# Narrow products of rounded halves in the last stage of a decoder kernel

## The edit

The full-precision copy `x_t` is gone. In all three layers the narrow product is made of three sums of rounded halves: the upper half of x with both halves of the narrow matrix, then the lower half of x with the upper half of the matrix. The lower half of x is taken straight from PSUM, and is made in layer 3 too. The narrow matrices get halves of their own: that of layer 1 once, those of layers 2 and 3 in each tile, by ScalarE and VectorE. The low-rank results are turned by a product with a rounded identity in place of a transpose. The filler heads are distributed a little differently, the same number in all. Hunks that only pass the new buffers on are left out.

```diff
@@ -155,13 +155,15 @@
             o_hi_done, o_split = sem("o_hi_done"), sem("o_split")
             o_hi = nc.alloc_sbuf_tensor_at("o_hi", [P, 2, CH, P], F32R, offset=place[0])
             place[0] += 2 * CH * P * 4
-            wr_a = after("wr_a", [P, DC, E + ER])
+            wr_a, wr_a_lo = after("wr_a", [P, DC, E + ER], "wr_a_lo")
             b1, b1_lo = after("b1", [ER, D], "b1_lo")
             bias = after("bias", [P, D])
             x1 = after("x1", [P, D])
 
             up2, up2_lo = after("up2", [2 * LOWS, D], "up2_lo")
-            down2 = after("down2", [P, TB, DC, R2])
+            down2, down2_lo = after("down2", [P, TB, DC, R2], "down2_lo")
+            ident_r = nc.alloc_sbuf_tensor_at("ident_r", [P, P], F32R, offset=place[0])
+            place[0] += P * 4
             assert place[0] <= v_start
             place = [v_start]
             w1, w1_lo = after("w1", [P, DC, D], "w1_lo")
...
...
@@ -1113,7 +1115,8 @@
 
         ends = [o_start(nc) + i * D * 4 for i in range(4)]
         x = nc.alloc_sbuf_tensor_at("x", [P, D], F32, offset=ends[0])
-        x_t = nc.alloc_sbuf_tensor_at("x_t", [P, DC, P], F32, offset=ends[1])
+        down2_hi = nc.alloc_sbuf_tensor_at("down2_hi", [P, TB, DC, R2], F32R, offset=ends[1])
+        down3_hi = nc.alloc_sbuf_tensor_at("down3_hi", [P, TB, DC, R3], F32R, offset=ends[1] + TB * DC * R2 * 4)
         xt_hi = nc.alloc_sbuf_tensor_at("xt_hi", [P, DC, P], F32R, offset=ends[2])
         xt_lo = nc.alloc_sbuf_tensor_at("xt_lo", [P, DC, P], F32R, offset=ends[3])
         low = sb("low", [P, ER])
@@ -1126,7 +1129,11 @@
         up2_hi = sb("up2_hi", [2 * LOWS, D], F32R)
         up3_hi = sb("up3_hi", [2 * LOWS, D], F32R)
         ups = ((up2, up2_hi, up2_lo), (up3, up3_hi, up3_lo))
+        wr_a_hi = sb("wr_a_hi", [P, DC, E + ER], F32R)
+        down3_at = nc.sbuf_base
         down3 = sb("down3", [P, TB, DC, R3])
+        down3_lo = nc.alloc_sbuf_tensor_at("down3_lo", [P, TB, DC, R3], F32R, offset=down3_at)
+        downs = ((down2, down2_hi, down2_lo), (down3, down3_hi, down3_lo))
         own2 = sb("own2", [P, TB, R2])
         own3 = sb("own3", [P, TB, R3])
         lang_i = sb("lang_i", [P, NT], I32)
@@ -1159,13 +1166,15 @@
         wo_hi_done, wo_split, wo_split_pool = sem("wo_hi_done"), sem("wo_split"), sem("wo_split_pool")
         chunk_done = sem("chunk_done")
         x1_done, x2_done, x2b_done, x3_done, x4_done = (sem(f"x{i}_done") for i in ("1", "2", "2b", "3", "4"))
-        x_turned, xt_out = sem("x_turned"), sem("xt_out")
+        x_turned = sem("x_turned")
         slim_done, low_done, low_turned, low_out = sem("slim_done"), sem("low_done"), sem("low_turned"), sem("low_out")
         wide_done = sem("wide_done")
         w_hi_done, w_lo_done = sem("fixed_hi_done"), sem("fixed_lo_done")
         up_hi_done, up_split = [sem("up2_hi_done"), sem("up3_hi_done")], [sem("up2_split"), sem("up3_split")]
+        down_hi_done, down_split = [sem("down2_hi_done"), sem("down3_hi_done")], [sem("down2_split"), sem("down3_split")]
         low_step = sem("low_step")
         xt_hi_done, xt_lo_done = sem("xt_hi_done"), sem("xt_lo_done")
+        ident_r_done = sem("ident_r_done")
         gate_step, gap_done, ratio_done, gates_done = sem("gate_step"), sem("gap_done"), sem("ratio_done"), sem("gates_done")
         down_in, up_in = [sem("down2_in"), sem("down3_in")], [sem("up2_in"), sem("up3_in")]
         out_stored = sem("out_stored")
@@ -1289,11 +1298,13 @@
                 nc.gpsimd.tensor_sub(up_lo[:, :], up[:, :], up_hi[:, :].bitcast(F32)).then_inc(up_split[i], 1)
 
             pool.wait_ge(w_hi_done, 1)
+            nc.gpsimd.tensor_sub(wr_a_lo[:, :, :], wr_a[:, :, :], wr_a_hi[:, :, :].bitcast(F32)).then_inc(w_lo_done, 1)
+            pool.wait_ge(w_hi_done, 2)
             for c in range(DC):
                 nc.gpsimd.tensor_sub(w1_lo[:, c], w1[:, c], w1_hi[:, c].bitcast(F32)).then_inc(w_lo_done, 1)
-            pool.wait_ge(w_hi_done, 2)
+            pool.wait_ge(w_hi_done, 3)
             nc.gpsimd.tensor_sub(b1_lo[:, :], b1[:, :], b1_hi[:, :].bitcast(F32)).then_inc(w_lo_done, 1)
-            pool.wait_ge(w_hi_done, 3)
+            pool.wait_ge(w_hi_done, 4)
             for c in range(DC):
                 nc.gpsimd.tensor_sub(w2_lo[:, c], w2[:, c], w2_hi[:, c].bitcast(F32)).then_inc(w_lo_done, 1)
             pool.wait_ge(w_small_in, 16 * 5)
@@ -1310,9 +1321,12 @@
 
             def x_turn_out(t, layer):
                 act.wait_ge(x_turned, t * LAYERS + layer + 1)
-                nc.scalar.activation(x_t[:, :, :].rearrange("p c n -> p (c n)"), turn[:, :], ACT.Copy).then_inc(xt_out, 1)
-                if layer < 2:
-                    nc.scalar.activation(xt_hi[:, :, :].rearrange("p c n -> p (c n)"), turn[:, :], ACT.Copy).then_inc(xt_hi_done, 1)
+                nc.scalar.activation(xt_hi[:, :, :].rearrange("p c n -> p (c n)"), turn[:, :], ACT.Copy).then_inc(xt_hi_done, 1)
+
+            def upper_down(t, i):
+                down, down_hi, _ = downs[i]
+                act.wait_ge(down_in[i], (t + 1) * 16 * TB)
+                nc.scalar.activation(down_hi[:, :, :, :], down[:, :, :, :], ACT.Copy).then_inc(down_hi_done[i], 1)
 
             def low_turn_out(t, layer):
                 n = 2 * low_width(layer)
@@ -1327,11 +1341,13 @@
 
             def chain(t, ahead, beyond):
                 x_turn_out(t, 0)
+                upper_down(t, 0)
                 upper_up(t, 0)
                 act.wait_ge(gap_done, t + 1)
                 nc.scalar.activation(ratio[:, :], gap[:, :], ACT.Exp).then_inc(ratio_done, 1)
                 low_turn_out(t, 0)
                 upper_up(t, 1)
+                upper_down(t, 1)
                 if ahead:
                     upper(t + 1, 2)
                 x_turn_out(t, 1)
@@ -1356,8 +1372,10 @@
             act.wait_ge(w_small_in, 16 * 5)
             for par in range(2):
                 act.wait_ge(o_stored[par], 16 * (B // 2))
+            nc.scalar.activation(wr_a_hi[:, :, :], wr_a[:, :, :], ACT.Copy).then_inc(w_hi_done, 1)
             nc.scalar.activation(w1_hi[:, :, :], w1[:, :, :], ACT.Copy).then_inc(w_hi_done, 1)
             upper(1, 0)
+            nc.scalar.activation(ident_r[:, :], ident[:, :], ACT.Copy).then_inc(ident_r_done, 1)
             nc.scalar.activation(b1_hi[:, :], b1[:, :], ACT.Copy).then_inc(w_hi_done, 1)
             nc.scalar.activation(w2_hi[:, :, :], w2[:, :, :], ACT.Copy).then_inc(w_hi_done, 1)
             upper(1, 1)
@@ -1373,9 +1391,16 @@
 
             def lower_x(t, layer):
 
-                dve.wait_ge(xt_hi_done, t * 2 + layer + 1)
-                nc.vector.tensor_tensor(xt_lo[:, :, :], x_t[:, :, :], xt_hi[:, :, :].bitcast(F32), ALU.subtract)\
+                dve.wait_ge(xt_hi_done, t * LAYERS + layer + 1)
+                nc.vector.tensor_tensor(xt_lo[:, :, :], turn[:, :].rearrange("p (c n) -> p c n", n=P),
+                                        xt_hi[:, :, :].bitcast(F32), ALU.subtract)\
                     .then_inc(xt_lo_done, 1)
+
+            def lower_down(t, i):
+                down, down_hi, down_lo = downs[i]
+                dve.wait_ge(down_hi_done[i], t + 1)
+                nc.vector.tensor_tensor(down_lo[:, :, :, :], down[:, :, :, :], down_hi[:, :, :, :].bitcast(F32), ALU.subtract)\
+                    .then_inc(down_split[i], 1)
 
             def halve_low(t, layer):
@@ -1409,6 +1434,7 @@
                 nc.vector.tensor_tensor(x1[:, :], projs[par][:, :], x1[:, :], ALU.add).then_inc(x1_done, 1)
                 if before:
                     result(t - 1)
+                lower_x(t, 0)
                 if ahead:
                     lower(t + 1, 1)
@@ -1421,7 +1447,6 @@
                 nc.vector.tensor_tensor(gap[:, :], top[:, 1:2], highest[:, :], ALU.subtract).then_inc(gap_done, 1)
                 link(nc.vector.max_index(top_i[:, :], top[:, :], logits[:, :]))
                 link(nc.vector.tensor_copy(top_f[:, :], top_i[:, :]))
-                lower_x(t, 0)
                 dve.wait_ge(ratio_done, t + 1)
                 link(nc.vector.tensor_scalar(denom[:, :], ratio[:, :], 1.0, 1.0 / MOE_SCALING, ALU.add, ALU.mult))
                 link(nc.vector.reciprocal(gate[:, 0:1], denom[:, :]))
@@ -1436,6 +1461,7 @@
                                         slim[:, E:E + ER].rearrange("p (e r) -> p e r", r=R1),
                                         gates[:, :].unsqueeze(2).broadcast_to([P, E, R1]), ALU.mult).then_inc(low_step, 1)
                 halve_low(t, 0)
+                lower_down(t, 0)
                 if ahead:
                     lower(t + 1, 2)
                 dve.wait_ge(wide_done, t * LAYERS + 1)
@@ -1447,11 +1473,13 @@
                 nc.vector.tensor_tensor(low[:, 0:LOWS], slim[:, 0:LOWS], own2[:, :, :].rearrange("p a r -> p (a r)"),
                                         ALU.mult).then_inc(low_step, 1)
                 halve_low(t, 1)
+                lower_down(t, 1)
                 if ahead:
                     lower(t + 1, 3)
```

(48 more changed lines are left out.)

## The computation

```python
# x: (64, 32, 512); adapters and the router's bias are picked by the sample's id
x = x + attention(x, Wq, Wk, Wv, Wo, ...)              # 32 query heads, 8 key heads, paged cache of 512 keys

base = jnp.einsum('btd,od->bto', x, W)                  # layer 1: mixture of 8 low-rank experts
logits = jnp.einsum('btd,ed->bte', x, Wr) + bias[:, None, :]
topw, topi = jax.lax.top_k(logits, 2)
weights = jax.nn.softmax(topw, axis=-1)
gates = jnp.sum(jax.nn.one_hot(topi, E) * weights[..., None], axis=-2)
h = jnp.einsum('btd,erd->bter', x, A)
x = x + base + 2.0 * jnp.einsum('bter,bte,eor->bto', h, gates, B)

base_out = jnp.einsum('bti,oi->bto', x, W) + b          # layer 2: one of 32 adapters per sample
lora_h = jnp.einsum('bti,bir->btr', x, lora_As[adapter_mapping])
x = x + base_out + 2.0 * jnp.einsum('btr,bro->bto', lora_h, lora_Bs[adapter_mapping])

Bx = jnp.einsum('bni,bri->bnr', x, B[adapter_ids])      # layer 3: one of 64 adapters per sample
x = x + jnp.einsum('bnr,bor->bno', Bx, A[adapter_ids])
```

## Where the time went without the edit

| | |
|---|---|
| time, median of 3 runs | 2354.17 us (2353.62 to 2356.63) |
| the profiled execution's own time | 2350.98 us |
| its span in the profile | 2349.1 us |
| TensorE busy | 2317.4 us (99%) |
| VectorE busy | 1489.8 us (63%) |
| ScalarE busy | 1357.4 us (58%) |
| GpSimd busy | 509.1 us (22%) |

### Its profile

How to read it: one execution, slowest core, us unless ns; L and a number is a source line. 1 busy time by engine, 2 the same in 40 slices (tenths; PEclk the granted TensorE clock), 3 DMA queues, 4 the chain that set the end, 5 groups by cost and what they waited for, 6 DMA issues and landing times.

```text
span 2349.1 us, 48514 instructions
## 1 busy us (share of the span) xinstructions
PE 2317.4 (99%) x14320; PEld 1997.8 (85%) x14320; DVE 1489.8 (63%) x4154; ACT 1357.4 (58%) x4300; POOL 509.1 (22%) x538
## 2 busy tenths in 40 slices
PE   8999999998999999999999999999999999999998
PEld 6887777777898888899999999999998888888886
DVE  5899999983666666666666666666665344334333
ACT  4888888864666666666666666666665222222221
POOL 5211121211223333332222222222223111111101
PEclk9999999998999999999999999999999999999999
DMA  5344454448988989899999898999996333333331
GB/s 205 92 126 114 110 130 113 112 118 308 356 285 285 286 280 291 280 293 288 293 292 289 289 290 288 287 297 292 289 291 206 96 101 94 102 99 105 98 97 47
DMA packets 400358, 488.62 MB, mean 208 GB/s; under 512 B 63136, under 2 KB 334752, under 8 KB 397216
## 3 DMA queue, kind: packets, MB, share of 16 engines
q1 hardware_dynamic: 363296, 351.93, 49.0%
q0 software_dynamic: 36864, 134.23, 17.3%
HBM read 397.89 MB, written 88.08 MB: 207 GB/s over the span
## 4 chain that ended last, share of the span: by engine, by line
PE 71%; DVE 20%; issue 6%; SPq 1%; DMA 1%; DVEq 1%; ACT 0%; ACTq 0%
PE s_bank L1010 18%; PE o_bank L1022 16%; PE pt L1057 8%; DVE q_t L668 5%; PE proj L1509 5%; PE proj L1511 5%; PE proj L1510 5%; DVE q_t L684 5%; DVE part_s L659 4%; DVE probs L977 2%; PE o_bank L1038 2%; PE wide L1551 1%; PE wide L1556 1%; PE slim L1540 1%; PE wide L1552 1%
## 5 line engine op out<-in xcount | busy, mean ns | idle before, releaser
L977 DVE CUSTOM_DVE_ANT_0 probs<-s_bank,mask 128x544 f32<-128x544 f32 x512 | 370.9, 724 | 437.1 <-PE s_bank L1010 317.2
L931 ACT ACTIVATE probs<-probs,neg_max 128x544 f32<-128x544 f32 x512 | 383.9, 750 | 411.1 <-DVE neg_max L977 411.1
L1010 PE MATMUL s_bank<-k_t,q_t 128*128 128x288 f32 (+1 forms) x2048 | 561.1, 397 | 11.2 <-ACT wo_early L533 5.1
L1022 PEld LDWEIGHTS o_bank<-p_t,v_c 128*128 128x128 f32 x4096 | 527.4, 192 | 29.6 <-DMA v_c<-in_v_rows,v_row 0.4
L1022 PE MATMUL o_bank<-p_t,v_c 128*128 128x128 f32 x4096 | 540.1, 275 | 0.0
L1010 PEld LDWEIGHTS s_bank<-k_t,q_t 128*128 128x128 f32 x2048 | 351.0, 191 | 73.3 <-DVE neg_max L977 10.9
L138 POOL DMA_INDIRECT v_c<-in_v_rows,v_row x256 | 255.9, 999 | 300.3 <-PE o_bank L1022 259.9
L1057 PE MATMUL pt<-ident,probs 128*128 128x128 f32 x2048 | 311.6, 275 | 0.0
L737 PE MATMUL acc<-w_hi,x_hi 128*128 128x512 f32 x764 | 304.3, 398 | 0.1
L903 ACT ACTIVATE p_t<-pt 128x512 f32<-128x512 f32 x512 | 296.1, 578 | 10.3 <-PE pt L1057 1.2
L738 PE MATMUL acc<-w_lo,x_hi 128*128 128x512 f32 x764 | 299.5, 392 | 0.0
(11 more groups left out here) (152 smaller groups left out, 3160.3 us busy)
## 6 DMA issues: line engine op xcount, KB each, us to landing
k_t<-in_k_pages SPq DMA_DIRECT2D x1024, 128.0 KB
q_spill<-wo_early SPq DMA_DIRECT2D x512, 64.0 KB, 1.8
q_t<-q_spill SPq DMA_DIRECT2D x64, 512.0 KB
o_spill<-o_t SPq DMA_DIRECT2D x64, 512.0 KB, 5.2
raw<-o_spill SPq DMA_DIRECT2D x64, 512.0 KB, 3.5
k_t<-in_w_qkv SPq DMA_DIRECT2D x11, 1024.0 KB, 5.7
v_spill<-wo_early SPq DMA_DIRECT2D x8, 1024.0 KB, 8.1
k_spill<-wo_early SPq DMA_DIRECT2D x128, 64.0 KB, 1.8
```

Source lines behind the costliest of these rows:

```text
L931: nc.scalar.activation(probs[:, j % SLOTS_P], probs[:, j % SLOTS_P], ACT.Exp, scale=-1.0, bias=neg_max[:, j % 2:j % 2 + 1], accum_out=row_ ...
L977: nc.vector.tensor_tensor_reduce(out=probs[:, j % SLOTS_P], in0=s_run, in1=mask[:, par], scale=-SCALE, scalar=3.0e38, op0=ALU.add, op1=ALU ...
L1010: last = pe.matmul(s_bank[:, columns].rearrange("p (s t) -> p s t", t=PSIZE), q_t[:, par, g], k_t[:, par, slots, g], start=True, stop=True)
L1022: last = pe.matmul(o_of(n), v_c[:, par, c, g * HD:(g + 1) * HD], p_t[:, i, c], start=g < QUAD and c == 0, stop=False)
```

## Measured

The kernel now needs 0.8% more time.

The changed kernel takes 2372.06 us (median of 4 runs, 2371.31 to 2373.87) against 2355.40 us of the kernel before on the same chip (2353.62 to 2357.16): a ratio of 1.008, 95% interval 1.0067 to 1.0093. It is slower by 0.8%, 16.7 us.

The account below looks back on a forecast made before the run. The prediction took TensorE to bound the last stage: 2354.2 us before, plus 21.6 for narrow products over 16 tiles and 1 for the last tile's wait, gave about 2377 us. Its range was 2361 to 2406 us, eight times in ten.

Parts of the forecast that it names:

- TensorE sets the pace in the last stage: Last stage: TensorE is the limit, busy 34.00 of 34.00 us a tile, so its slots per tile count.
- A narrow rounded product has a floor of about 0.11 us, set by its weight load: Narrow products, last stage: each rounded one costs about 0.11 us, held by its weight load; 36 a tile cost 3.96 us.
- 1.35 us more a tile, 21.6 us over 16 tiles: Narrow products, last stage: 3.96 us a tile in place of 2.61, 1.35 more, 21.6 us over 16 tiles.
- The low-rank turns keep their pace: Low-rank turns, last stage: assumed to keep their number and pace, so no time was added for them.
- The copy of x is hidden, and filler heads cover the wait for its lower half: Last stage: dropping the 599 ns copy per layer gains nothing; three filler heads, 2.1 us, cover the lower half's wait.
- About 1 us more in the last tile, from the wait for the lower half of x: Last tile, without filler: the narrow product must wait for the lower half of x, about 1 us more.
- The products of the last tile cost what they cost in any other, 1.35 us: Last tile: its narrow products were counted like any other tile's, 1.35 us more, within the 21.6 us over 16 tiles.
- A pace of 0.06 us for a narrow rounded product: Strongest opposite case: narrow rounded products at half the floor, 36 cost 2.2 us, 0.4 less than before, about 2348 us.
- A price of 0.23 us for one of 136 columns: Dearer case: a first-layer rounded product costs as much as a full-precision one, 1.4 us a tile again, about 2400 us.

## Looking back

### Why the prediction was right, and what it had wrong in the last tile

The main cause of the 16.7 us (2355.40 to 2372.06) is the count of narrow products on TensorE, which is the limit of the last stage: busy for 34.00 of 34.00 us in a tile before the change and for 35.00 of 35.00 after it. Before, the narrow full-precision products of a tile ran as 24 records, 2.61 us; now there are 36 narrow rounded products of 0.11 us, 4.0 us. With the 12 products a tile of the upper half of x and the lower half of the matrix left out the kernel took 2350.0 us, and with one full-precision product per layer put back and the splits kept, 2352.7 us, against 2352.2 for the kernel before on that chip.

- **TensorE sets the pace in the last stage.** Right. The turn of x came back every 34.02 us and now every 35.27. Every product added is paid in full.
- **A narrow rounded product has a floor of about 0.11 us, set by its weight load.** Right where the granted clock is 1.00, which is the whole of the last stage but its last tile, though it was taken from full-precision records, as no narrow rounded product stood in the trace before. It measured 0.111 to 0.112 us, at 136 and at 64 columns alike. With only 64 of the 128 weight columns loaded for 10 of the 12 products it fell to 0.059 to 0.063 us and the kernel to 2346.6 us, with the moving side unchanged: the weight load is the floor. The Trainium skill ("TensorE: Matmul & The Clock Gate", section "LDWEIGHTS (loading the stationary operand)") gives a weight load about P / 1.2 ns, P being the columns of the stationary side. An estimate from that page is 107 ns for 128 columns and 53 ns for 64; the runs measured 111 and about 60, so at a granted clock of 1.00 the rule holds here for the rounded type, with 4 to 10 ns on top; at 0.50 the slot with 128 columns was 0.21 us, twice what the page's formula gives.
- **1.35 us more a tile, 21.6 us over 16 tiles.** A little high ahead of the last tile: 1.25 us a tile in the steady state and 1.28 on average were measured, 19.25 us over the 15 tiles between the first and the last tile's first turn, where 15 x 1.35 is 20.25. Leaving out 12 products gave back 1.33 us a tile, so the term per product was right; what the sum left out is the entry of each product. From its first weight load to the first load of what follows a narrow product held TensorE for 1.04 us in layer 1 and 1.01 in layer 2, and now for 1.46 and 1.45. Taking layer 3 like layer 2, that is 3.06 us a tile and now 4.36, 1.30 more.
- **The low-rank turns keep their pace.** Right: two of them hold TensorE for 0.34 us before and after.
- **The copy of x is hidden, and filler heads cover the wait for its lower half.** Right in the steady state: with one full-precision product per layer (8 records) put back, and all splits kept, the turn of x came back every 33.99 us. ScalarE's copies and VectorE's added subtractions (busy time up from 1489.8 to 1520.7 us) cost nothing there.
- **About 1 us more in the last tile, from the wait for the lower half of x.** Right in size by luck, and wrong in its cause. With the 12 products left out and every split and wait kept, the last tile took 25.73 us, against 24.91 before: 0.8 more. But the wait did not show up. VectorE had the lower half ready 1.1 us before its first product in layers 2 and 3, and 0.3 us before it in layer 1, as the products of the upper half run first. The 0.8 us is the sum of 0.8 less up to the second turn of x (the subtraction that makes the lower half, 0.69 us, no longer stands in VectorE's work on the gates), 0.7 more in layer 2 and 0.9 more in layer 3.
- **The products of the last tile cost what they cost in any other, 1.35 us.** This term was short. The last tile took 28.56 us, 2.8 more than with the 12 products left out. In layers 2 and 3 a product takes 0.21 us there, at a granted clock of 0.50, so four more of them cost 0.85 us a layer and not 0.45. Layer 2 had that clock before the change too (1.97 us for its 8 records); layer 3 had not, its 8 records ran at 1.00 and took 1.1 us. Another 0.7 of the 2.8 us is the later start of layer 2's narrow product, behind a transfer. ScalarE's timeline in the changed kernel:

```profile
2350.36 0.63 ACT L1340 ACTIVATE up_hi<-up 128x512 fp32r<-128x512 f32 x1 [2.79 <-DMA up<-in_a_rows]
2350.90 0.40 ACT L1329 ACTIVATE down_hi<-down 128x256 fp32r<-128x256 f32 x1
2351.20 0.58 ACT L1324 ACTIVATE xt_hi<-turn 128x512 fp32r<-128x512 f32 x1
```

The turn of that layer began at 2349.37 us, and x was rounded only from 2351.20 on, 1.83 us later, behind the rounding of two gathered matrices, the first of which had waited for its transfer. With the 12 products left out that was 1.10 us (2329.87 to 2330.97), with the same order of operations. Each kernel was profiled in one execution, so whether the transfer lands that late in every execution of the changed kernel stays open, and no run keeps the 36 products and moves ScalarE's order.

The misses in size nearly cancel, which is luck too: 20.25 us for 15 tiles and 2.35 for the last one were forecast, 19.25 and 3.65 (24.91 to 28.56) came out of the traces. The medians differ by less, 16.7 us (15.8 to 21.9 by the interval), as of the profiled executions the one before the change was short of its median by 4.4 us and the changed one above its own by 1.8.

The two other cases that were weighed did not come about. A pace of 0.06 us for a narrow rounded product, and with it a time of about 2348 us, came only where 64 weight columns were loaded in place of 128. A price of 0.23 us for one of 136 columns did not show up at the full clock: it costs what one of 64 columns costs.

### What to carry to other kernels

Count a narrow product by its weight loads and not by its columns. Up to 136 columns, the widest narrow product here, a product of three rounded sums costs 12 loads of 128 weight columns where a full-precision one costs 8 records of about the same length (about 1.33 us, 12 x 0.111, against 0.84 to 0.93 us). In a stage that TensorE limits, put narrow products into that form only if a term can be left out or the stationary side can be made narrower; the runs compare the two forms for narrow products alone. And look at the last tile of a pipelined loop by itself, waits, transfers and granted clock: here it lost 3.65 us, where a tile with filler lost 1.25.

### What the runs showed of the hardware that was not expected

- A rounded product with 64 weight columns starts every 0.059 to 0.063 us, one with 128 every 0.111 us, at the same moving side. In the 64-weight form the number of moving columns begins to show (0.063 at 136, 0.059 at 64).
- At a granted clock of 0.50 (1.2 GHz) the slot with 128 weight columns is 0.21 us, against 0.111 at 1.00 (2.4 GHz), and with 64 weight columns 0.11 us (in the last tile of that kernel), against 0.059.
- In the last tile, without filler, the granted clock fell in both kernels. Before the change it was 1.00 from 2322 to 2329 us, with TensorE busy for 4.82 of 7.00 us, then about 0.5 in the products of layer 2, where TensorE was busy almost throughout (5.87 of 6.00 us), and 1.00 again for the narrow product of layer 3. In the changed kernel it was 1.00 from 2342 to 2349 us (busy for 5.47 of 7.00 us), 0.50 from 2351.9 to 2359 (busy for 7.08 of 7.10), 0.93 on average over the next 4 us (busy for 2.29 of 4.00), and 0.50 for layer 3.
